# Last batch's rows in a space of their own, weight splits by halves and on GpSimd, and a shorter wait before the returned rows

### What is the reference?

```python
logits = xf @ gate_w.T
weights, selected = jax.lax.top_k(softmax(logits), 2)
weights = weights / weights.sum(axis=-1, keepdims=True)
for e in range(8):
    g = jax.nn.silu(xf @ w1[e].T)      # w1, w3: 512 x 256
    u = xf @ w3[e].T
    y = g * u @ w2[e].T                # w2: 256 x 512
    out = out + cw[:, e:e + 1] * y     # cw: the token's weight for e, 0 if not chosen
```

### What was edited?

- The rows of the last batch are built in another buffer, `row_last`, which lies in the attention's `work` space, after the last use of that space, so that the writes into it wait for no scatter. The scatters of the batch before it are issued one unit earlier, with the last batch's normalising factor between the two.
- The up weights are split in halves (one of the two chunks of 128 features each). For experts 5 to 7 one half is split in each of the first tiles, on ScalarE between the silu and the next copy, in place of a whole expert at the end of a tile. The low parts of the down weights of experts 4 to 7 move from VectorE to GpSimd, in two operations there.
- The transfers of the late experts' weights are cut into pieces of 1024 elements.
- VectorE computes with four more small operations how many tiles hold tokens. SyncE waits for the scatters of these tiles only, in place of all 39, and issues all 16 transfers that bring rows back; before, SyncE and ScalarE issued eight each. SyncE waits for the rest of the scatters at the end.

```diff
@@ -161,7 +163,13 @@
     hr = sb("hr", [P, 2])
     x2 = sb("x2", [P, H])
     row = sb("row", [P, K_TOP, RW])
-    row_hi, row_lo = (row[:, 0, 0:H].bitcast(f16)[:, i * H:(i + 1) * H] for i in range(2))
+    row_last = work[:, 0:K_TOP * RW].rearrange("p (k n) -> p k n", k=K_TOP)
+
+    def row_of(b):
+        return row_last if isinstance(b, int) and b == B - 1 else row
+
+    def row_part(b, i):
+        return row_of(b)[:, 0, 0:H].bitcast(f16)[:, i * H:(i + 1) * H]
     x2T = sb("x2T", [P, KC, P])
     lg = sb("lg", [P, E_])
...
@@ -291,13 +300,13 @@
         expert_down(sp, m, wdown, 7)
         for e in (4, 5):
             sp.wait_ge(s.attn, NU * (B - 1) + DOWN_SLOT[e] + 1)
-            expert_down(sp, m, wdown, e)
+            expert_down(sp, m, wdown, e, max_dma_last_dim=PIECE)
         sp.wait_ge(s.heads, NU * B)
-        expert_up(sp, m, wup, 6)
+        expert_up(sp, m, wup, 6, max_dma_last_dim=PIECE)
         sp.wait_ge(s.attn, NU * (B - 1) + DOWN_SLOT[6] + 1)
-        expert_down(sp, m, wdown, 6)
-        sp.wait_ge(m.xw_lo, 1)
-        expert_up(sp, m, wup, 7)
+        expert_down(sp, m, wdown, 6, max_dma_last_dim=PIECE)
+        sp.wait_ge(m.xw_lo, KC)
+        expert_up(sp, m, wup, 7, max_dma_last_dim=PIECE)
         sp.wait_ge(s.spare_in, 16)
 
     def tensor(pe):
...
@@ -474,19 +483,25 @@
             if n == NU * (B + 1):
                 act.wait_ge(m.w_in[0], 32)
                 act.wait_ge(s.proj, NU * (B - 1) + 1)
-                nc.scalar.activation(w_hi[:, 0, :, :], m.up_raw[0], ACT.Copy, scale=WS).then_inc(m.xw_hi, 1)
+                for c in range(KC):
+                    nc.scalar.activation(w_hi[:, 0, c, :], m.up_raw[0][:, c, :], ACT.Copy, scale=WS).then_inc(m.xw_hi, 1)
 
         def routing(b, u):
             if u == R_T and has(b - 2):
                 need_b(act, s.x2T_ps, b, -1)
                 nc.scalar.activation(x2T[:, :, :], ps_kT[:, KW:KW + KC * P].rearrange("p (c s) -> p c s", c=KC),
                                      ACT.Copy).then_inc(s.x2T_ok, 1)
-                need_b(act, s.sent0, b, -2, 16)
-                nc.scalar.activation(row_hi, x2[:, :], ACT.Copy).then_inc(s.x2_hi, 1)
+                if isinstance(b, int) and b == B + 1:
+                    act.wait_ge(s.normed, NU * B)
+                else:
+                    need_b(act, s.sent0, b, -2, 16)
+                nc.scalar.activation(row_part(b - 2, 0), x2[:, :], ACT.Copy).then_inc(s.x2_hi, 1)
             if u == R_COPY and has(b - 2):
                 need_b(act, s.x2_lo, b, -1)
-                need_b(act, s.sent1, b, -2, 16)
-                nc.scalar.activation(row[:, 1, 0:H].bitcast(f16), row[:, 0, 0:H].bitcast(f16), ACT.Copy).then_inc(s.x2_copied, 1)
+                if not (isinstance(b, int) and b == B + 1):
+                    need_b(act, s.sent1, b, -2, 16)
+                nc.scalar.activation(row_of(b - 2)[:, 1, 0:H].bitcast(f16), row_of(b - 2)[:, 0, 0:H].bitcast(f16),
+                                     ACT.Copy).then_inc(s.x2_copied, 1)
             if u == R_LOGIT and has(b - 2):
                 need_b(act, s.lg_ps, b, -1)
...
@@ -599,9 +614,10 @@
         def first_expert_low(n):
 
             if n == NU * (B + 1) + R_T:
-                dve.wait_ge(m.xw_hi, 1)
-                nc.vector.scalar_tensor_tensor(out=w_lo[:, 0, :, :], in0=m.up_raw[0], scalar=WS, in1=w_hi[:, 0, :, :],
-                                               op0=ALU.mult, op1=ALU.subtract).then_inc(m.xw_lo, 1)
+                for c in range(KC):
+                    dve.wait_ge(m.xw_hi, c + 1)
+                    nc.vector.scalar_tensor_tensor(out=w_lo[:, 0, c, :], in0=m.up_raw[0][:, c, :], scalar=WS, in1=w_hi[:, 0, c, :],
+                                                   op0=ALU.mult, op1=ALU.subtract).then_inc(m.xw_lo, 1)
 
         def statistics(b):
...
@@ -865,16 +881,30 @@
         dve.wait_ge(s.planned, 11)
         nc.vector.tensor_scalar(m.expi[:, :], expf[:, :], float(E_ - 1), None, ALU.min).then_inc(s.exp_ok, 1)
 
+        nc.vector.tensor_tensor(goalf[:, :], src[:, E_ - 1:E_].to_broadcast([P, SENDS]), c_sb[:, C_TILE:C_TILE + SENDS],
+                                ALU.subtract).then_inc(s.planned, 1)
+        dve.wait_ge(s.planned, 14)
+        nc.vector.tensor_scalar(goalf[:, :], goalf[:, :], 1.0 / SENDS, 0.5 - 0.5 / SENDS, ALU.mult, ALU.add).then_inc(s.planned, 1)
+        dve.wait_ge(s.planned, 15)
+        nc.vector.tensor_scalar(goalf[:, :], goalf[:, :], 2.0 ** 23, None, ALU.add).then_inc(s.planned, 1)
+        dve.wait_ge(s.planned, 16)
+        nc.vector.tensor_scalar(m.goal[:, :], goalf[:, :], 2.0 ** 23, 16.0, ALU.subtract, ALU.mult).then_inc(s.planned, 1)
+
     def gpsimd(pool):
         def input_factor(bx):
             need_b(pool, s.xvar, bx, 1)
             nc.gpsimd.tensor_tensor(xr[:, 1:2], xr[:, 0:1], neghalf[:, 0:1], ALU.pow).then_inc(s.xfac, 1)
 
-        def send(k, done):
+        def send(k, done, rows):
 
             nc.gpsimd.tensor_tensor(pmark[:, k:k + 1], neghalf[:, 0:1], neghalf[:, 0:1], ALU.mult)
             nc.gpsimd.indirect_dma_start(out=m.rows[:, :], out_offset=bass.IndirectOffsetOnAxis(ap=posi[:, k:k + 1], axis=0),
-                                         in_=row[:, k, :], in_offset=None).then_inc(done, 16)
+                                         in_=rows[:, k, :], in_offset=None).then_inc(done, 16)
...
@@ -882,10 +912,12 @@
                 pool.wait_ge(s.pads_sent, 16 * E_)
             need_b(pool, s.tail0, b, -1)
             need_b(pool, s.pos_ok, b, -1)
-            send(0, s.sent0)
+            send(0, s.sent0, row_of(b - 2))
+            if isinstance(b, int) and b == B:
+                factor(B + 1)
             need_b(pool, s.x2_copied, b, -1)
             need_b(pool, s.tail1, b, -1)
-            send(1, s.sent1)
+            send(1, s.sent1, row_of(b - 2))
 
         def centred(u):
...
-            if u == R_SEND and has(b - 2) and not (isinstance(b, int) and b == B):
+                nc.gpsimd.tensor_tensor(row_part(b - 2, 1), x2[:, :], row_part(b - 2, 0), ALU.subtract).then_inc(s.x2_lo, 1)
+
+            if u == R_SEND and has(b - 2):
                 both_sent(b)
-            if isinstance(b, int) and (b, u) == (B + 1, R_STAT):
-                both_sent(B)
...
-    LATER = {0: ((1, 4),), 1: ((0, 4),), 2: ((1, 5),), 3: ((0, 5),), 4: ((1, 6),), 5: ((0, 6),), 6: ((1, 7), (0, 7))}
+    UP_AT = {0: (4, (0, 1)), 1: (5, (0,)), 2: (5, (1,)), 3: (6, (0,)), 4: (6, (1,)), 5: (7, (0,)), 6: (7, (1,))}
+    DOWN_AT = {1: 4, 3: 5, 5: 6, 7: 7}
...
+
+    def tokens_sent(eng):
+        eng.wait_ge(a.s.planned, 17)
+        goals = [eng.value_load(m.goal[0:1, i:i + 1], min_val=16, max_val=16 * ((NT - i + R - 1) // R)) for i in range(R)]
+        for i in range(R):
+            eng.wait_ge(sent[i], goals[i])
 
     def all_sent(eng):
         for i in range(R):
@@ -1051,12 +1087,14 @@
         for n in range(NT + L_HT):
             slot(n // R, n % R)
 
-        all_sent(sp)
+        tokens_sent(sp)
         for i in range(B // PAIR):
-            rows_back(sp, i, 0)
+            for k in range(K_TOP):
+                rows_back(sp, i, k)
         for i in range(0, B // PAIR, 2):
             result(sp, i, s.stored0)
         sp.wait_ge(s.stored0, 16 * B // PAIR // 2)
+        all_sent(sp)
...
@@ -1090,11 +1128,12 @@
         rounds(pe, slot, LAST)
 
     def scalar(act):
-        def up_high(e):
+        def up_high(e, chunks=range(KC)):
             act.wait_ge(m.w_in[e], 32)
             if e >= UP_SLOT[2]:
-                act.wait_ge(m.xw_lo, e - 1)
-            nc.scalar.activation(m.w_hi[:, e, :, :], m.up_raw[e], ACT.Copy, scale=WS).then_inc(m.xw_hi, 1)
+                act.wait_ge(m.xw_lo, KC * (e - 1))
+            for c in chunks:
+                nc.scalar.activation(m.w_hi[:, e, c, :], m.up_raw[e][:, c, :], ACT.Copy, scale=WS).then_inc(m.xw_hi, 1)
 
         def down_high(e):
             act.wait_ge(m.xp_in[e], 16)
@@ -1116,6 +1155,8 @@
                 nc.scalar.activation(sg[:, u % 2, :], ps_g[u % 2][:, :], ACT.Silu, scale=1.0 / WS).then_inc(s.silu, 1)
                 if live(r, u + AHEAD):
                     tile_load(r, u + AHEAD)
+                if isinstance(r, int) and R * r + u in UP_AT:
+                    up_high(*UP_AT[R * r + u])
                 need(act, s.h_ok, r, u + 1)
                 landed(act, ht_in, r, u - 2)
                 nc.scalar.activation(hh[:, u % 2, 0:F_], hf[:, u % 2, :], ACT.Copy).then_inc(s.h_hi, 1)
@@ -1125,9 +1166,8 @@
                 need(act, s.down, r, k + 1)
                 landed(act, sent, r, k - R)
                 nc.scalar.activation(y[:, k % R, :], ps_d[k % 2][:, 0:H], ACT.Copy, scale=meta[:, k % R, 0:1]).then_inc(s.y_ok, 1)
-            if isinstance(r, int):
-                for up, e in LATER.get(R * r + u, ()):
-                    (up_high if up else down_high)(e)
+            if isinstance(r, int) and R * r + u in DOWN_AT:
+                down_high(DOWN_AT[R * r + u])
 
 
...
```

(61 more changed lines are left out.)

### Where does the old version spend its time?

How to read it: one execution, slowest core, us unless ns; L and a number is a source line. 1 busy time by engine, 2 the same in 40 slices (tenths; PEclk the granted TensorE clock), 3 DMA queues, 4 the chain that set the end, 5 groups by cost and what they waited for, 6 DMA issues and landing times.

```text
span 1050.4 us, 22849 instructions
## 1 busy us (share of the span) xinstructions
PE 922.4 (88%) x6344; PEld 691.3 (66%) x6345; DVE 875.4 (83%) x2276; ACT 828.8 (79%) x2262; POOL 549.0 (52%) x483
## 2 busy tenths in 40 slices
PE   1569999999999999999999999999998548899990
PEld 0347787878777787778787777878786414455550
DVE  6999999899999999998999999998988776433334
ACT  4689999989898999999898989999897356343430
POOL 3655565665656565665656565756655212223230
PEclk9589999999999999999999999999999869999996
DMA  9600030000000000000000000000028627777767
GB/s 351 262 1 1 32 122 11 7 11 5 10 5 15 0 15 0 15 10 5 10 5 15 0 15 0 15 10 5 10 68 197 219 66 134 146 167 160 165 136 255
DMA packets 90792, 70.28 MB, mean 67 GB/s; under 512 B 65680, under 2 KB 84368, under 8 KB 88688
## 3 DMA queue, kind: packets, MB, share of 16 engines
q1 hardware_dynamic: 78464, 52.16, 18.1%
q0 software_dynamic: 3408, 9.34, 2.9%
q10 hardware_dynamic: 8880, 8.30, 2.9%
HBM read 43.01 MB, written 15.53 MB: 56 GB/s over the span
## 4 chain that ended last, share of the span: by engine, by line
PE 47%; issue 22%; POOL 14%; DVE 8%; DMA 5%; ACT 2%; ACTq 1%; SPq 0%; POOLq 0%; DVEq 0%
PE ps_qkv L358 8%; PE ps_s L340 6%; POOL sfac L913 6%; PE ps_o L402 6%; PE ps_y L390 6%; PE ps_qkv L1072 4%; PE ps_pT L377 3%; PE ps_qT L417 3%; POOL rows L876 3%; POOL pp L905 3%; PE ps_qT L1072 2%; PE ps_qkv L368 2%; PE ps_o L1085 2%; PE ps_s L1085 2%; PE ps_pT L1072 2%
## 5 line engine op out<-in xcount | busy, mean ns | idle before, releaser
L913 POOL TENSOR_TENSOR sfac<-svar,neghalf 128x6 f32<-128x6 f32 x128 | 253.5, 1981 | 178.9 <-DVE svar L735 178.9
L358 PE MATMUL ps_qkv<-w_parts,xsq 128*128 128x512 f16 (+1 forms) x1024 | 194.2, 334 | 23.0 <-DVE w_parts L589 20.2
L517 ACT ACTIVATE pp<-ps_s,nmax 128x128 f32<-128x128 f32 x512 | 185.1, 403 | 17.4 <-DVE nmax L718 14.3
L905 POOL TENSOR_TENSOR pp<-pp,rinv 128x512 f32<-128x512 f32 x128 | 133.8, 1046 | 102.1 <-DVE rinv L714 101.8
L358 PEld LDWEIGHTS ps_qkv<-w_parts,xsq 128*128 128x128 bf16 x1024 | 101.7, 100 | 80.9 <-issue 28.9
L340 PE MATMUL ps_s<-qkT 128*128 128x128 f32 x1024 | 136.6, 277 | 0.0
L390 PE MATMUL ps_y<-wp_parts,catq 128*128 128x256 f16 x1024 | 132.7, 273 | 2.4 <-DVE catq L780 2.4
L402 PE MATMUL ps_o<-pT,vv 128*128 128x256 f32 x512 | 131.7, 380 | 0.0
L545 ACT ACTIVATE qkT<-ps_qT,lnq 128x512 f32<-128x512 f32 x128 | 105.6, 825 | 27.9 <-PE ps_kT L417 27.9
L340 PEld LDWEIGHTS ps_s<-qkT 128*128 128x128 f32 x1024 | 125.8, 194 | 0.1
L740 DVE TENSOR_TENSOR work<-work,sfac 128x768 f32<-128x768 f32 x128 | 122.9, 960 | 0.0
(11 more groups left out here) (184 smaller groups left out, 1809.4 us busy)
## 6 DMA issues: line engine op xcount, KB each, us to landing
w_parts<-in_wunit SPq DMA_DIRECT2D x7, 1024.0 KB, 10.2
qkT<-rows ACTq DMA_DIRECT2D x39, 129.0 KB, 2.5
w_parts<-in_wup SPq DMA_DIRECT2D x4, 1024.0 KB, 5.0
wp_parts<-in_wpunit SPq DMA_DIRECT2D x7, 512.0 KB, 16.0
rows<-in_pads SPq DMA_DIRECT2D x8, 387.0 KB, 9.3
w_raw<-in_wup SPq DMA_DIRECT2D x3, 1024.0 KB, 6.8
ctx_raw<-in_ctxT SPq DMA_DIRECT2D x16, 128.0 KB, 2.0
h_all<-in_x SPq DMA_DIRECT2D x1, 1920.0 KB, 17.4
```

The lines of the kernel that those rows point to most:

```text
L358: last = nc.tensor.matmul(dst, xq[:, version, c, :], wt[:, u, c, lo:lo + w], start=(c == 0 and half == 0), stop=(c == KC - 1 and half == 1))
L517: last = nc.scalar.activation(pp[:, k % 2, j, :], ps_s[:, j * P:(j + 1) * P], ACT.Exp, bias=nmax[:, k % 2, j:j + 1], scale=1.0, accum_out= ...
L905: nc.gpsimd.tensor_tensor(pp[:, k % 2, :, :], pp[:, k % 2, :, :], rinv[:, k % 2, :].unsqueeze(2).to_broadcast([P, UH, P]), ALU.mult).then_ ...
L913: nc.gpsimd.tensor_tensor(sfac[:, k % 2, :], svar[:, :], neghalf[:, :], ALU.pow).then_inc(s.fac, 1)
```

### What were the times without the change?

| what | value |
|---|---|
| median of 3 runs | 1051.73 us (1049.75 to 1053.6) |
| profiled execution's own time | 1052.26 us |
| its span in the profile | 1050.4 us |
| busy over the span: TensorE, VectorE, ScalarE, GpSimd | 922.4, 875.4, 828.8, 549.0 us |
| chain that ended last: TensorE, issue, GpSimd, VectorE, DMA, ScalarE | 47%, 22%, 14%, 8%, 5%, 2% |
| first tile's first matmul starts at | 855.08 us |

### What happened to the run time?

The edit saved 0.78% of the run time.

The changed kernel took 1042.83 us (median of 4 runs, 1040.86 to 1045.94) against 1051.01 us before (1049.75 to 1053.6): ratio 0.9922, 95% interval 0.9904 to 0.9939. Run once more beside the kernel before, it took 1041.28 us against 1052.56 us: ratio 0.9888, interval 0.9870 to 0.9907. So the change is worth 8 to 11 us.

A forecast was written before the change was run, and what follows sets the result against it. The prediction took three places that follow each other on the path to the end, so their gains add: routing 4.5, first ten tiles 4, return 6 us. The sum, 14.5 us, gives 1037 us, range 1030 to 1045 us.

The forecast's parts named there:

- routing of the last batch: Last batch's routing: without ScalarE's two waits of 4.00 and 3.98 us, the last scatters begin 4.5 us earlier.
- first tiles: First ten tiles: TensorE busy 40.80 of 47.00 us, so better placed splits give at most 6.2 us; 4 us taken.
- return of the rows: End of the kernel: returning rows starts before the last tile's scatter, at 1030.03 us until now; 6 us taken.
- the positions wait for the second scatter of the batch before: Last batch's routing: positions still wait for this scatter, issued at 834.98 us and moving only some 2.5 us earlier.
- GpSimd is slower: First ten tiles: one reason, with latencies at the start, for taking 4 us of the possible 6.2 us.
- SyncE's own last transpose: Return: sets the start near 1023 us if three of 39 tiles are empty; with one or two, near 1027 us.
- One queue instead of two: Return: all 16 issues on one queue take about 8 us, less than the transfers themselves need.
- The strongest counter-case, 1056 us: Return and first tiles: one queue eats the third gain, GpSimd's low parts outweigh the first; chance of slower 0.04.

### Why was the prediction right in its mechanism and too large in its sum?

The forecast was 1037 us, 14.5 us off, from three parts that add: routing of the last batch 4.5, first tiles 4, return of the rows 6. The kernel took 1042.83 us in the first comparison (8.2 us less) and 1041.28 us in the second (11.3 us less). The stretches of the trace sum to 11.0 us.

- **Main cause: the last batch's routing no longer waits for the scatters of the batch before.** ScalarE stood for 4.00 and 3.98 us in front of its writes into the shared row buffer, and the logits, the choice of experts and the ranks queued behind them. With space of their own for the rows, and the scatters of the batch before issued earlier, the stretch from the last residual sum to the first tile's first matmul fell from 24.95 to 19.23 us. With this part alone put into the kernel before, that stretch fell to 19.65 us and the time by 4.5 us (1048.02 against 1052.56 us); with this part alone undone it was 24.31 us again and the two waits were 3.61 and 3.70 us.
- **The two halves of this part, own space and earlier scatters, were never run apart, and by the traces the earlier scatters may be the larger.** All times here count from the last residual sum, and the positions of the last batch's rows, which its scatters need, are the goal: they were cast at 13.47 us before and at 7.86 us after. Positions have to wait for the second scatter of the batch before, which landed at 11.84 us before. Estimate for own space alone: with that landing the positions come no sooner than 11.84 us, 1.6 of the 5.6 us. Estimate for earlier scatters alone: they landed at 6.2 and 6.7 us after, so the shared buffer would have been free then, where the two writes had started at 7.46 and 11.92 us; the same operations behind them bring the positions near 9.6 us, 3.9 of the 5.6 us.
- **This term was a little too small, 4.5 for 5.7 us.** The forecast let the positions wait for the second scatter of the batch before, which it took to move only some 2.5 us earlier. That scatter was issued 2.2 us earlier (2.66 us behind the residual sum in place of 4.85), but it also landed 4.0 us after its issue in place of 7.0, at 6.66 us, and the positions had no wait left. Why it landed sooner no run shows; the smaller pieces of the weight transfers were not needed for it, since with the routing part alone in the kernel before it took 3.2 us.
- **The first ten tiles gave 3.3 us, and 2.4 us were left from the first tile to the last (161.74 to 159.35 us); forecast 4.** Splits by halves, together with the smaller transfers, do shorten the first tiles, but the low parts on GpSimd took part of it back. An expert cost GpSimd 3.24 + 2.13 us for what VectorE does in one operation of 1.22 us. Meanwhile VectorE's copy of two columns took up to 1.94 us in place of 0.16, ending with GpSimd's operation, and ScalarE's next split waited up to 1.51 us for GpSimd. With the low parts back on VectorE the tiles took 156.49 us, 5.25 us less than before, and the kernel 1038.99 us. The failed step was "GpSimd is slower" as a small deduction: off the busiest engine is not off its path. The Trainium skill says of this, in "SBUF — State Buffer", section "Who interferes with whom", that VectorE and GpSimd share one port pair, that a VectorE copy can take the pair, and that the second of the two to issue then blocks fully. The trace agrees for the copies that start during GpSimd's subtraction: 1.94 us, of which 1.91 us was GpSimd's remaining time. Copies that start during GpSimd's multiplication took 0.16 to 0.92 us, most of them ending well before it, so there the traces don't show full blocking. Which share of the 1.7 to 2.9 us that GpSimd's part cost is this blocking, and which is ScalarE's waits, was not separated; nor were the halves from the smaller transfers.
- **The return gave 2.9 us, forecast 6; this is the largest miss.** The forecast rightly named what would set the start: SyncE's own last transpose. It left out that the wait for the tiles with tokens begins with four reads of counts into SyncE's registers, one after the other, placed behind that transpose. They took 3.1 us: with the reads moved to earlier tiles the start came 6.37 us behind the last tile's first matmul in place of 9.51 us, which is where the forecast had put it, and the kernel took 1037.48 us. The price could be read from the trace of the kernel before: eight such reads between SyncE's transfers of padding rows left gaps of 0.83 us each there, which makes 3.3 us for four. In the trace after, SyncE shows no work for 3.33 us; a scatter landed at the end of this gap and looks like the releaser, though nothing waited for it.
- **One queue instead of two** took 21.21 us in place of 20.37 us from the first returned row to the end; with the old return put back it was 20.43 us. Over all traces it was 21.2 to 21.5 us with one queue and 20.3 to 20.4 us with two. The forecast had set this at nothing. In the new order the last tiles' scatters run at the same time, so the 0.8 to 1.1 us aren't proven to be the queue's.
- **The misses partly cancel.** The routing gave 1.2 us more than forecast, the tiles 1.6 us less, the return 3.1 us less. That 1042.83 us still lies inside the range of 1030 to 1045 us owes something to luck.
- **The strongest counter-case, 1056 us, did not come**: GpSimd's part lost 1.7 to 2.9 us, not more than the routing gained, and one queue lost about 1 us.

### What carries over to other kernels?

A buffer that is reused once per iteration can cost nothing in the loop (one batch earlier the same write, at 822.50 us in the trace before, shows no wait), but in the last iteration, where nothing else fills the time, each wait for its last reader is on the path: look there first. Issue that last reader as early as its data allow, and give the last iteration its own space if another tile is dead by then. Work moved to GpSimd has to be priced with what it holds up on VectorE and ScalarE. Register reads that a wait needs belong well ahead of it: here they ran one after the other on a queue that shows them as idle, and a trace in which the same engine already makes such reads between transfers gives their price.

### What was not expected of the hardware?

Four reads of a small integer from on-chip memory into SyncE's registers took 3.1 us, some 0.8 us each, and appear in no row of the trace. GpSimd's multiplication by a constant over 128x1024 fp32 values, with one input, took longer in the changed kernel's trace (2.77 us at the shortest, 3.49 us at the longest) than its subtraction with two inputs (2.12 to 2.44 us).
